# Message multiplies first in a turn of the graph sweep, the six group sums after them

### Which function is being tuned?

```python
h_all = jnp.einsum('ni,roi->rno', node_repr, weight)     # node_repr = layernorm(x)
msgs = h_all[edge_types, src]
messages = jax.ops.segment_sum(msgs, dst, num_segments=node_repr.shape[0])
x = x + messages + bias
...
logits = jnp.einsum('bsd,de->bse', x, gate_w) + gate_b   # x = layernorm(x)
top_probs, top_idx = jax.lax.top_k(jax.nn.softmax(logits, axis=-1), 2)
```

### What was edited?

In a turn of the loop, and in the turn peeled off ahead of it, `messages` moves from behind the fourth group sum to the head, and `turn_x2` from behind the third sum to behind the second.

```diff
                     def turn(i, at, norm=True):
 
+                        messages(v0 + i - 1, 1 - at, (v0 + i) * NG + HALF)
                         window(v0, i, 3)
                         window(v0, i, 4)
-                        window(v0, i, 5)
                         if norm:
                             turn_x2(v0 + i - 2)
+                        window(v0, i, 5)
                         window(v0, i + 1, 0)
                         if norm:
                             gate_logits(v0 + i - 2)
-                        messages(v0 + i - 1, 1 - at, (v0 + i) * NG + HALF)
                         window(v0, i + 1, 1)
                         window(v0, i + 1, 2)
```

### Where does the old version spend its time?

The page is one execution under the profiler, slowest core; times in us unless marked ns, Lnnn a source line. Parts: engine busy times, 40 slices in busy tenths (PEclk is TensorE's granted clock), DMA queues, the critical chain, the costliest instruction groups (busy, mean ns, idle before and its releaser), DMA issues.

```text
span 1186.5 us, 18150 instructions
## 1 busy us (share of the span) xinstructions
PE 811.6 (68%) x4527; PEld 666.7 (56%) x4528; DVE 517.2 (44%) x1480; ACT 262.8 (22%) x390; POOL 661.6 (56%) x614
## 2 busy tenths in 40 slices
PE   1356566666666776578767668566998889887860
PEld 1234455555555555466555556455887778776750
DVE  6753333334434344334333436885443334332227
ACT  5601111111112211111111113311222223221113
POOL 1366555555555665565565554045658674876444
PEclk9777688788878888797887879768898889998785
DMA  9434333333333322232232322335445554553325
GB/s 219 134 89 120 112 111 115 111 106 106 111 106 106 106 84 81 83 110 75 80 92 76 97 75 63 129 129 191 141 160 195 185 163 160 164 165 104 91 86 153
DMA packets 91426, 141.83 MB, mean 120 GB/s; under 512 B 13143, under 2 KB 65835, under 8 KB 91402
## 3 DMA queue, kind: packets, MB, share of 16 engines
q0 software_dynamic: 25680, 70.16, 20.6%
q1 hardware_dynamic: 48800, 56.26, 14.9%
q10 hardware_dynamic: 16922, 15.15, 4.0%
HBM read 108.59 MB, written 32.93 MB: 119 GB/s over the span
## 4 chain that ended last, share of the span: by engine, by line
PE 41%; issue 19%; another core or an unknown queue 17%; DVE 11%; DVEq 4%; ACT 4%; DMA 3%; POOL 1%; ACTq 1%; SPq 1%; POOLq 0%
PE ps L1423 14%; PE ps L1562 11%; PE ps L1544 6%; PE ps L1411 5%; DVE hot L982 2%; PE ps L1570 2%; DVE store L1000 2%; ACT store L699 1%; PE ps L1453 1%; DMA acc<-in_x 1%; DVEq L1000 1%; PE ps L1528 1%; DVE stat L1017 1%; DVE acc L1013 1%
## 5 line engine op out<-in xcount | busy, mean ns | idle before, releaser
L541 POOL DMA_INDIRECT got<-x_tab,idx x425 | 403.7, 950 | 322.7 <-DVE idx L1002 174.2
L1411 PE MATMUL ps<-hot,got 125*128 125x256 f16 x1700 | 230.0, 294 | 82.2 <-issue 55.5
L1411 PEld LDWEIGHTS ps<-hot,got 125*128 125x128 f16 x1700 | 175.6, 105 | 136.0 <-issue 98.2
L1000 DVE TENSOR_TENSOR store<-store,ps 128x512 f32 x150 | 102.8, 685 | 331.9 <-PE ps L1411 128.3
L1423 PE MATMUL ps<-part,store 128*128 128x256 f32 x800 | 221.4, 440 | 15.2 <-issue 14.1
L1423 PEld LDWEIGHTS ps<-part,store 128*128 128x128 f32 x800 | 178.0, 226 | 49.1 <-issue 19.6
L1562 PE MATMUL ps<-part,operands 128*128 x696 | 193.1, 430 | 4.1 <-issue 2.6
L1562 PEld LDWEIGHTS ps<-part,operands 128*128 128x128 f32 x696 | 139.3, 207 | 35.9 <-issue 5.8
L982 DVE TENSOR_SCALAR hot<-key_row,pass,drel 125x256 f16<-125x256 f16 x425 | 125.6, 352 | 62.9 <-issue 62.9
L1544 PE MATMUL ps<-part,operands 128*128 x696 | 104.8, 304 | 37.6 <-DVE operands L1288 37.6
L1544 PEld LDWEIGHTS ps<-part,operands 128*128 128x128 f32 x696 | 93.2, 203 | 40.4 <-issue 40.4
(11 more groups left out here) (229 smaller groups left out, 641.9 us busy)
## 6 DMA issues: line engine op xcount, KB each, us to landing
store<-in_L_ffn_w SPq DMA_DIRECT2D x48, 512.0 KB
y_tab<-ffn SPq DMA_DIRECT2D x9, 896.0 KB
y_tab<-ffn ACTq DMA_DIRECT2D x58, 128.0 KB
xs_tab<-x_sb SPq DMA_DIRECT2D x14, 512.0 KB
ffn<-xs_tab ACTq DMA_DIRECT2D x55, 128.0 KB
got<-x_tab,idx POOLq DMA_INDIRECT x425
acc<-in_x SPq DMA_DIRECT2D x5, 560.0 KB
x_tab<-got SPq DMA_DIRECT2D x5, 560.0 KB
```

The costliest lines, as they stand in the source:

```text
L541: nc.gpsimd.indirect_dma_start(got[:, c, :], None, x_tab, bass.IndirectOffsetOnAxis(ap=idx[:, c:c + 1], axis=0)).then_inc(gathered[c], 16)
L1000: v.tensor_tensor(window, window, ps[:, WIN_BANK[g], :].rearrange("p (q n) -> p q n", n=WIN), ALU.add).then_inc(win_added, 1)
L1411: last = mm(ps[:, WIN_BANK[g], k * KEYS:(k + 1) * KEYS], got[0:CE, c, a * DIM + k * P:a * DIM + (k + 1) * P], hot[0:CE, g % HOT, c - c0, : ...
```

### What were the times without the change?

| | before |
|---|---|
| time, median of 3 | 1200.22 us (1191.17 to 1212.71) |
| profiled execution: time / span | 1188.19 us / 1186.5 us |
| TensorE multiplies busy | 811.6 us (68%) |
| VectorE busy | 517.2 us (44%) |
| ScalarE busy | 262.8 us (22%) |
| GpSimd busy | 661.6 us (56%) |
| granted TensorE clock, mean | 0.824 |

### What was predicted before the run?

The prediction took no engine as full: engines waiting for one another and late instructions bound the sweep, above a gather floor of 21 us a turn. It summed 1200 - 53 + 58 to about 1205 us, range 1155 to 1250.

### What happened to the run time?

New time over old: 1.082, so slower.

The kernel became slower: 1291.4 us (median of 4, 1290.89 to 1296.44) against 1206.47 us for the kernel before, a ratio of 1.082 with a 95% interval of 1.077 to 1.087. The ratios of this document compare the fast executions of both kernels alone, without the slower state that some executions fall into, so they differ a little from the quotients of the medians (here 1.070). The profiled execution took 1290.89 us, with a span of 1289.1 us, 102.6 us more than the span before.

A forecast was written before the change was run, and what follows sets the result against it.

The forecast's parts named there:

- The limit: In the 25-tile sweep: no engine full, a 27.4 us turn of engines waiting, above some 21 us of GpSimd gathers.
- shift rather than vanish: In the sweep: GpSimd's waits for indices, 124.5 us in 480, move elsewhere because VectorE's six additions crowd together.
- The gain of 53 us: At TensorE's gate multiply: half of the 4.6 us idle a turn goes, 2.3 us a turn over 23 turns.
- The cost of 58 us: Ahead of the messages: TensorE waits about 2.5 us a turn for VectorE's addition of the latest sum, over 23 turns.
- under the messages: At the turn's start: ScalarE's and VectorE's work, 9.87 us at the slower clock, runs while TensorE does the messages.
- The side named as the strongest other one: In the sweep: unbroken gathers, instructions late at other places, none of the 53 us won; about 1258 us; slower had chance 0.35.

### Why was the prediction wrong?

**The main cause.** The kernel became slower because the messages (the multiplies of a complete buffer by the relation matrices), moved to the head of the turn, came to stand in one chain with VectorE and GpSimd. They wait for VectorE's addition of the sum just made, which comes only behind a run of eleven gathers, and the next turn's gathers wait for the sums behind them. So the messages' 9 to 10 us are covered by gathers in part only: GpSimd has the gathers of two sums to work off where it had those of four, and in the turn read from the timeline it runs dry for 8.16 us where its pause in the old order was 3.83 us. Four changes to the kernels show it. With both waits taken from the messages (they read constants, and nobody needs their result), and everything else in the new place, the kernel took 1182.3 us, 1.008 times the kernel before. With half of the messages left out a turn of the new order lost 3.8 us, a turn of the old order 0.9 us. With the transpose alone moved nothing was lost (0.980). With the gathers, and so the late signals, left out of both orders a turn of the new one was still 4.0 us longer (20.2 and 16.2 us). There it was TensorE's time that grew, so what part the late signals have in the loss with gathers stays open.

**The limit.** The prediction said that the turn of 27.4 us is made of engines waiting for one another, with some 21 us of gathers as a floor. That was right, and the turn of 32.1 us stays above that floor. But it went on that GpSimd's waits for indices would shift rather than vanish. They grew, from 7.3 to 11.9 us a turn, and this growth is the loss. This row, and not TensorE's own waits, should have carried the sum. (It also put the sweep between about 180 and 740 us. In the kernel before, the first messages of a turn start at 107.41 us, so that the 23 turns it reckoned with fit.)

**The gain of 53 us.** The prediction expected half of TensorE's idle time ahead of the gate multiply (the small product of a transposed tile with the gate's matrix) to go, since other engines' work would run under the messages, and half to stay, since late instructions stay late. All of it went: the 48.4 + 31.6 us in 480 us are no longer in the list of waits. Yet none of it was won. TensorE got through its six sums sooner and waited the longer for VectorE, 14.9 us a turn. Time saved on an engine that waits further on is not saved on the path.

**The cost of 58 us.** The prediction sized the new wait for VectorE's last addition at 2.5 us a turn, from VectorE's own operations. Without gathers that wait is 3.3 us, so as a count of VectorE's work it was about right. With gathers it is 14.9 us, since VectorE stands still ahead of the last two additions until the run of eleven gathers has been issued (in the turn read from the timeline an addition at 517.89 us, with its sum recorded as done before 506.48). Such standstills are in the old order too: gathers lengthen its turn by 11.2 us and that of the new order by 11.9 us. So the price of the move is not this wait but the growth of the turn, 4.7 us. Left out altogether was TensorE's clock: in 260 to 500 us the granted clock fell from 0.83 to 0.76. That is a small part of the loss, as the messages of the whole kernel were busy for 228.8 us in place of 221.4.

**The step that failed.** It is the sentence that puts ScalarE's and VectorE's work "under the messages" as a gain, and prices the new dependency as VectorE's 2.5 us alone. The dependency joins VectorE's last addition, the messages, the first sum and the gathers into one chain, so its price is the time for which GpSimd runs dry while the messages run: 4.6 us more a turn of waiting for indices. The side named as the strongest other one, slower at 1258 us, was the side it came to, but its reason (late instructions elsewhere and no gain) was not the cause, and its time was too short by 33 us.

### What carries over to other kernels?

When a long operation moves to just behind the result that it needs, look at what it covered in its old place: the work queued on the other engines at that moment is its cover, and an engine that feeds the next turn must still have work for as long as the operation runs. Price the move by the idle time of that feeding engine, not by the wait that the moved operation gets. To see whether an operation lies on the path, cut it in half in both orders and compare what a turn loses; to see whether a wait is the cause, feed it constant data and leave everything in place, and look for a second wait behind the first.

### What did the runs show of the hardware?

TensorE's results reach the other engines late while gathers come in. In the kernel after, the record of two sums ends at 506.48 us, and VectorE, which waits for the first of them, adds it at 517.89, behind the last of eleven gathers issued until 515.25. Without gathers the wait that contains this falls from 15 to 3.3 us, so the gathers cause it. The trace also keeps the times at which TensorE raised the semaphore of these sums: 517.51 for the first and 517.64 for the second, 0.13 us apart, while their records end at 505.17 and 506.48, 1.31 us apart. So the second sum was not multiplied between the two signals: its signal at least was held up, and both came out together behind the run of gathers. What holds them up, and whether the first sum was itself late, these runs do not show. Where GpSimd had no gather to issue the signal came at once: two sums recorded until 534.11 us raised the semaphore for the last time at 534.12. The Trainium skill, page "Perfetto Trace Analysis", section "Summary: the profiler window per engine type", says that TensorE's recorded end is an estimate and that the way of the semaphore is hidden from the record. This trace agrees: the 11.2 us from 506.48 to 517.64 stand in no record of the sum.

Gathers set the pace of the old order's turn. Leaving them out took it from 27.4 to 16.2 us, and the kernel to 918.92 us, where the kernel before took 1203.15 us on the same chip. TensorE was then busy for 173.5 of 180 us at a granted clock of 1.00 (2.4 GHz), and its messages took 7.15 us.
